# First unit of the decay attention transferred during the last feed-forward chain of the expert attention, into a buffer that both stages share

**Profile.** How to read it: one execution, slowest core, us unless ns; L and a number is a source line. 1 busy time by engine, 2 the same in 40 slices (tenths; PEclk the granted TensorE clock), 3 DMA queues, 4 the chain that set the end, 5 groups by cost and what they waited for, 6 DMA issues and landing times. The chain is left out here.

```text
span 6024.0 us, 72988 instructions
## 1 busy us (share of the span) xinstructions
PE 5419.6 (90%) x25792; PEld 2257.2 (37%) x25792; DVE 4261.4 (71%) x4714; ACT 2550.7 (42%) x2900; POOL 2488.5 (41%) x1169
## 2 busy tenths in 40 slices
PE   7988986899999999999999999958888877887999
PEld 2333333333333344333433343323332222222777
DVE  6999898877777776777677867556667878871222
ACT  5655663232223233322322333225565666675332
POOL 4888887466556655566555546410000000000000
PEclk9999998899999999999999999969998999998999
DMA  4555554011111110101011110021111110100000
GB/s 147 187 184 185 182 188 156 22 38 27 28 25 26 27 35 21 30 20 41 23 27 28 39 27 22 22 53 33 34 38 28 26 25 22 23 1 30 4 4 8
DMA packets 133557, 314.62 MB, mean 52 GB/s; under 512 B 29644, under 2 KB 50516, under 8 KB 132916
## 3 DMA queue, kind: packets, MB, share of 16 engines
q1 hardware_dynamic: 132596, 308.92, 17.8%
q10 hardware_dynamic: 612, 1.03, 0.1%
HBM read 268.05 MB, written 23.86 MB: 48 GB/s over the span
## 5 line engine op out<-in xcount | busy, mean ns | idle before, releaser
L2374 DVE TENSOR_REDUCE n_MX<-ps 128x2 f32<-128x1024 f32 (+1 forms) x896 | 972.7, 1108 | 253.7 <-PE ps L2209 171.2
L1896 POOL TENSOR_TENSOR s_PA<-s_PA,s_TMP 128x1024 f32<-128x1024 f32 x384 | 909.1, 2367 | 317.8 <-ACT s_TMP L1481 290.0
L2314 ACT ACTIVATE n_P<-ps 128x1024 f32<-128x1024 f32 (+2 forms) x896 | 815.9, 932 | 446.1 <-PE ps L2227 225.7
L1481 ACT ACTIVATE s_TMP<-ps 128x1024 f32<-128x1024 f32 x512 | 523.4, 1025 | 1123.3 <-PE ps L1316 1111.6
L766 POOL TENSOR_TENSOR m_PR<-m_HH,m_CS 128x1024 f32<-128x1024 f32 x256 | 606.1, 2384 | 162.5 <-issue 146.9
L1645 DVE TENSOR_REDUCE s_MX<-ps 128x2 f32<-128x1024 f32 x512 | 592.5, 1201 | 4.3 <-PE ps L1299 4.2
L1299 PE MATMUL ps<-s_QF 64*128 64x512 f32 x2048 | 501.8, 607 | 72.3 <-DVE XTB L1637 45.4
L1637 DVE TENSOR_TENSOR XTB<-ps,s_GVJ 128x1024 f32<-128x1024 f32 x256 | 312.9, 1222 | 358.3 <-PE ps L1290 356.3
L1312 PE MATMUL ps<-s_QF 64*128 64x512 f32 x2048 | 552.6, 616 | 5.3 <-DVE s_MX L1645 4.2
L2256 PE MATMUL ps<-n_P,n_VA 128*32 128x512 f32 (+3 forms) x3584 | 531.1, 591 | 18.7 <-ACT n_P L2314 18.3
L543 PE MATMUL ps<-m_PR,ident 128*128 128x512 f32 x1024 | 506.2, 622 | 11.1 <-DVE m_ZS L735 6.5
(11 more groups left out here) (337 smaller groups left out, 7592.6 us busy)
## 6 DMA issues: line engine op xcount, KB each, us to landing
m_CS<-m_rows_c SPq DMA_DIRECT2D x256, 512.0 KB, 3.9
m_BS<-m_rows_c SPq DMA_DIRECT2D x80, 512.0 KB, 5.6
s_WV<-in_s_v SPq DMA_DIRECT2D x32, 512.0 KB, 3.6
s_TA<-XTB SPq DMA_DIRECT2D x256, 64.0 KB, 2.3
s_WO<-in_s_o SPq DMA_DIRECT2D x32, 512.0 KB, 4.0
n_QS<-n_parts SPq DMA_DIRECT2D x192, 64.0 KB
n_KS<-n_parts SPq DMA_DIRECT2D x180, 64.0 KB
n_parts<-n_PT SPq DMA_DIRECT2D x14, 768.0 KB, 3.3
```

Of the source, the lines that this page charges most:

```text
L1481: s.activation(self.P[g % 4], ps, ACT.Exp).then_inc(*r.take(step))
L1896: g.tensor_tensor(PA, PA, P, ALU.add).then_inc(self.add_done, 1)
L2314: s.activation(self.P[(32 * n + 8 * hp + t) % 3][q][:, :, lo:512], ps.rearrange("p (h n) -> p h n", h=2)[:, :, lo:512], ACT.Exp, scale=sca ...
L2374: v.tensor_reduce(self.MX[:, q, :, hp, t], ps.rearrange("p (h n) -> p h n", h=2)[:, :, 0:width], AX.X, ALU.max).then_inc(*r.take(step))
```

**Starting point.**

| | us |
|---|---|
| median of 3 runs | 6028.28 |
| lowest, highest of them | 6021.22, 6040.69 |
| the profiled execution, its own time | 6025.78 |
| its span in the trace | 6024.0 |
| PE busy | 5419.6 (90%) |
| DVE busy | 4261.4 (71%) |
| ACT busy, POOL busy | 2550.7 (42%), 2488.5 (41%) |

**Reference program.**

```
q_rot = _rotate(q, cos, sin)
k_rot = _rotate(k, cos, sin)
scores = einsum('bhqd,bhkd->bhqk', q_rot, k_rot) / sqrt(dh)
decay_bias = -(d_mat / xi) * e_g
scores = where(causal, scores + decay_bias, -inf)
attn = softmax(scores, axis=-1)
out = einsum('bhqk,bhkd->bhqd', attn, v)
```

**Patch.**

`TMP` of the expert attention becomes `c.shared`, which is not given back at the stage's end, and `QS[0]` and `KS[0]` of the next stage are its two halves. A step "d_load" stands in the expert attention's list right behind the last "f_load": SP waits there until the last product with values, the last sum and the bias pieces are done, and issues the 30 transfers of unit 0 (`unit_rows`, the former `load`). So SP and ACT no longer issue them at the start of the next stage. The copy of the values into `VA[0]` on DVE moves from the start of that stage to behind row 18 of unit 0, and waits for `zero_g` 6.

```
+def unit_rows(e, c, W, n, q, k, base, done):
+
+
+    s, g = n // 2, n % 2
+    if n < 3 or 8 <= n < 11:
+        for hh in range(2):
+            at = 64 * hh + base
+            e.dma_start(k[at:at + 3, :, :].bitcast(F32), W["n_ones"]).then_inc(done, 16)
+    if n < 8:
+        for side, dst in enumerate((q, k)):
+            for hh in range(2):
+                src = c.pieces[side, g].rearrange("(p c k) n -> c k p n", c=2, k=12)
+                e.dma_start(dst[64 * hh + 48:64 * hh + 60, :, :], src[hh]).then_inc(done, 16)
+    e.wait_ge(c.parts_out, 32 * (s + 1))
+    for i, (qa, ka) in enumerate(PRODUCTS):
+        for part, dst in ((qa, q), (3 + ka, k)):
+            src = c.parts[s % 2, 64 * g:64 * g + 64, part, :].rearrange("(p c r) n -> c r p n", c=2, r=8)
+            for hh in range(2):
+                at = 64 * hh + 8 * i
+                e.dma_start(dst[at:at + 8, :, :], src[hh]).then_inc(done, 16)
...
@@ -818,6 +843,9 @@
         keep = lambda name, shape, dt=F32: ctx.enter_context(nc.sbuf_tensor(name, shape, dt))
         c.Y, c.wd = keep("Y", [128, NB * NT, D]), keep("wd", [128, 6, 128])
         c.EM, c.small = keep("EM", [128, 6, 128], BF16), keep("small", [128, 4])
+        c.shared = keep("shared", [128, 4096])
+        c.first = [c.shared[:, 2048 * u:2048 * u + 2048].bitcast(BF16).rearrange("p (h n) -> p h n", h=4) for u in range(2)]
+        c.qk_in = [ctx.enter_context(nc.semaphore(f"n_qk_in{u}")) for u in range(3)]
...
-        self.TMP = sb("TMP", [128, 4096])
+        self.TMP = c.shared
@@ -915,8 +943,9 @@
                 next(first, None)
             else:
                 self.turn(m, rows, vs, ahead)
-        for _ in self.ffn(NB - 1):
-            pass
+        for i, _ in enumerate(self.ffn(NB - 1)):
+            if i == 0:
+                out.append(("d_load", 0))
         return out
@@ -1199,6 +1228,11 @@
                 sp.wait_ge(self.t_v, 3 + 2 * (step[2] + 1))
                 for g in range(2):
                     sp.dma_start(c.pieces[step[2], g], self.stripe(step[2], g)).then_inc(c.pieces_out, 16)
+            elif kind == "d_load":
+                sp.wait_ge(self.values_done, 16 * 8 * NB)
+                sp.wait_ge(self.add_done, 7 * 16 * NB)
+                sp.wait_ge(c.pieces_out, 64)
+                unit_rows(sp, c, W, 0, *c.first, 60, c.qk_in[0])
...
-        self.QS = [sb(f"QS{u}", [128, 4, L], BF16) for u in range(3)]
-        self.KS = [sb(f"KS{u}", [128, 4, L], BF16) for u in range(3)]
+        self.QS = [c.first[0], *(sb(f"QS{u}", [128, 4, L], BF16) for u in (1, 2))]
+        self.KS = [c.first[1], *(sb(f"KS{u}", [128, 4, L], BF16) for u in (1, 2))]
...
+        self.qk_in = c.qk_in
...
@@ -2004,11 +2035,13 @@
 
     def order(self):
         self.out = out = []
-        out.extend([("load", 0), ("consts", 0), ("load", 1)])
+        out.extend([("consts", 0), ("load", 1)])
         stream, side = self.stream(), self.source(1)
         count = [len(list(self.rows(n))) for n in range(self.N)] + [0, 0]
         for i in range(count[0]):
             next(stream)
+            if i == 18:
+                out.append(("first_v", 0))
             if i % 3 == 2:
                 next(side, None)
...
             elif kind == "load":
-                self.load(sp, n, (0,) if n == 0 else (0, 1))
+                if n > 2:
+                    r.taken(sp, self.last_col[n - 3])
+                unit_rows(sp, self.c, W, n, self.QS[n % 3], self.KS[n % 3], self.base(n), self.qk_in[n % 3])
...
     def scalar(self, s):
         c, r, n_ = self.c, self.r, self.n
-        self.load(s, 0, (1,))
...
@@ -2331,14 +2341,15 @@
         own.n = c.own_count
         v.memset(self.MX[:, 1, :, :, :], -3e38).then_inc(self.mx_done, 1)
         v.wait_ge(self.mx_done, 1)
-        v.wait_ge(self.zero_g, 1)
-        v.tensor_copy(self.VA[0][:, :, :, 0:8],
-                      c.Y[:, NT:2 * NT, :].rearrange("p t (h r) -> p t h r", h=16)).then_inc(self.va0_done, 1)
         for step in self.steps:
             kind, n = step[0], step[1]
             ps = r.ap(step) if step in r.q else None
             if kind in ("norm", "norm2", "g_norm"):
                 self.layer_norm(v, own, step)
+            elif kind == "first_v":
+                v.wait_ge(self.zero_g, 6)
+                v.tensor_copy(self.VA[0][:, :, :, 0:8],
+                              c.Y[:, NT:2 * NT, :].rearrange("p t (h r) -> p t h r", h=16)).then_inc(self.va0_done, 1)
```

More of the change, by code:

```diff
@@ L810, in stats_scale @@
     v.scalar_tensor_tensor(S[:, 7, :], c.mv[:, :, 0], -1.0, S[:, 6, :], ALU.mult, ALU.mult).then_inc(*done)
+PRODUCTS = [(0, 0), (0, 1), (1, 0), (1, 1), (0, 2), (2, 0)]
+def unit_rows(e, c, W, n, q, k, base, done):
[16 more added lines that the diff above has]
+                e.dma_start(dst[at:at + 8, :, :], src[hh]).then_inc(done, 16)
 class SwitchHead:
@@ L1896, in gpsimd @@
                     g.tensor_tensor(PA, PA, P, ALU.add).then_inc(self.add_done, 1)
-PRODUCTS = [(0, 0), (0, 1), (1, 0), (1, 1), (0, 2), (2, 0)]
 class NarrowAttentions:
@@ L1925, in __init__ @@
         self.glnp = sb("glnp", [128, 2, 128])
-        self.parts, self.pieces, self.parts_out = c.parts, c.pieces, c.parts_out
+        self.parts, self.parts_out = c.parts, c.parts_out
         self.steps = self.order()
@@ L1943, in __init__ @@
             self.loaded[n] = mine + self.loaded.get(n - 3, 0)
-        self.qk_in = [ctx.enter_context(nc.semaphore(f"n_qk_in{u}")) for u in range(3)]
+        self.qk_in = c.qk_in
         for name in ("consts_in", "zero_g", "va0_done", "norm_done", "f_done", "hi_done",
@@ L2108, in sync @@
                                      self.M3[32 * hh:32 * hh + 32, i, :]).then_inc(self.m_in, 16)
[L2110 to L2123, removed]
-                    sp.dma_start(dst[64 * hh + 48:64 * hh + 60, :, :], src[hh]).then_inc(self.qk_in[n % 3], 16)
-        sp.wait_ge(self.parts_out, 32 * (s + 1))
-        for i, (qa, ka) in enumerate(PRODUCTS):
-            for side in sides:
-                part, dst = (qa, 3 + ka)[side], (q, k)[side]
-                src = self.parts[s % 2, 64 * g:64 * g + 64, part, :].rearrange("(p c r) n -> c r p n", c=2, r=8)
-                for hh in range(2):
-                    at = 64 * hh + 8 * i
-                    sp.dma_start(dst[at:at + 8, :, :], src[hh]).then_inc(self.qk_in[n % 3], 16)
     def weights(self, s):
```

**Forecast.** The prediction took unit 0's transfers, which PE waits for at the stage boundary, as the bound. 18.1 gained less 0.43, 2.60, 0.37 and 0 gave 14.7 us off, or 6013.6 against the median 6028.28; range 6003 to 6026.

**After the run.** New time over old: 0.9977, so close to no change.

Over 20 runs of each, the changed kernel's median is 6019.34 us (6010.52 to 6029.94), that of the kernel before 6034.90 (6021.22 to 6043.34). The ratio is 0.9977, interval 0.9971 to 0.9983: **13.9 us or 0.23% faster**, between 10.3 and 17.5 (the two medians themselves lie 15.6 apart). The two profiled executions do not show it: 6025.51 after and 6025.78 before.

What follows compares the result with a forecast made beforehand.

Steps and rivals of the forecast that it cites:

- Gross gain: At the stage boundary, PE's first row product starts at 3961.5 instead of 3979.64: 18.1 us gained.
- The transfers' cover: In the chain ahead of the boundary, unit 0's transfers fill the buffer by 3903, 58 us early, at no cost.
- The clearings hold the scalings: In unit 0's layer norm, POOL's memsets delay DVE: L181 by 0.43 us, L189 by 2.60, eight scalings by 0.37.
- The rival that they hold nothing: At the layer norm, memsets do not delay scalings; only the boundary counts: 18.1 us gained, 6010.2; chance 0.15.
- The copy: Behind row 18, the values' copy fits into DVE's 2.43 us wait for the key side: cost 0, bounds 0 and 1.5.
- The clock: For PE's query and key side products, no change: 0 us, bounds 3.6 less to 4.4 more for two blocks.
- The sum: Over the whole kernel, 18.1 - 0.43 - 2.60 - 0.37 - 0 = 14.7 us off the profiled execution.
- The time: Whole kernel at 6013.6 us, against the median 6028.28 of the runs shown.
- the same distance still there at the stage's end: Sign of being right: the lead of about 14.7 us behind the norm remains at the end of the stage.
- the rival of the clock: Later in the stage, PE running at 1.2 GHz takes the gain back: 6033.3 us, slower than before; chance 0.08.

Runs made afterwards that it cites:

- load at the end: Changed kernel with SP holding the 30 early transfers until the last sum of the feed-forward chain; 6036.52 us, ratio 1.0000 to the kernel before.
- copy alone again: Second run of the kernel before with only the values' copy moved behind row 18; the first run's median was 6029.12 us against 6032.75, ratio 0.9998.

**Why the prediction was right, and where it missed.**

**Gross gain: right in kind, and measured on a good execution.** PE starts at the boundary, 12.93 after its last work (forecast 13); the first row moved by 18.2 against the profile shown. But the place it moved from is not fixed: 18.2, 21.1, 21.3 and 21.8 in four executions with the transfers at the stage's start. The 18.1 was the low end of that, and the sum named no spread for it.

**The transfers' cover: held, though the transfers took longer.** 11.3 us of issuing (forecast 12.1), but 21.9 to the last packet, where the forecast called 18.3 the price in company and had the buffer full by 3903: it was 3909.3. Of the 58 us to spare 55 were left, so nothing hung on it. From the end of the last products with values to DVE's memset it is 76.9 before and 77.0 after, so the chain above them lost at most 0.1. That they would cost their full price without the cover is what load at the end shows.

**The clearings hold the scalings: right, the terms a little large.** L181 0.36 (forecast 0.43), L189 2.33 (2.60), the eight scalings 0.08 (0.37): 2.8 instead of 3.4. Moving the clearings took the 2.8 away, two more clearings added 6.2 to the scalings. The rival that they hold nothing falls. By the rule of the Trainium skill ("SBUF — State Buffer", section "SBUF: two separate sides") each small clearing could have got between two scalings, 0.74 in all and 14.3 in the sum; the trace shows 0.08: the three ran in one piece from 3974.82 to 3975.57, and the scalings began only at 3975.02.

**The copy: right.** 0.85, with 0.30 of it POOL's L2467; DVE's wait for the key side behind it is 1.66 where it was 2.43. Alone it changes no median.

**The clock: taken as 0, it cost 0.7 on the path, inside its bounds.** The query products took 5.68 (4.79 in the first profile of the kernel before, not the 5.77 taken for either block), the key products 6.22 (5.77): 1.35 more. The products for the values, which the prediction left out, gave 0.63 back (3.15 instead of 3.78). The step that missed is the sentence that the change alters nothing ahead of the products: the norm held by the clearings does, and without the hold they take 3.67 and 5.10. The 3.67, most of it seen at a granted clock of 1.00, is also less than the 3.96 set as the least for eight. So the clearings cost 5.2 at the mark, of which the prediction saw 3.4.

**The sum** was 14.7; the mark shows 14.6 against the first profile, 18.0 to 18.2 against the second. At unit 3 the two profiles of each give 10.2 to 14.2, and the runs 13.9. That 14.7 and 14.6 agree so closely is partly luck: 0.6 too much for the clearings and 0.7 too little for the clock cancel, and the profile that was shown had the earliest first row of the four.

**The time** came out 5.7 above the forecast, because the kernel before did: its median over 20 runs is 6034.90, not 6028.28 of 3. By the ratio, 0.9977 of the latter is 6014.4. The prediction noted that the profiled execution lay 2.5 under that median; it lay 9.1 under the one of 20.

**The test that failed:** "the same distance still there at the stage's end". In the two profiles it has shrunk from 14.6 to 3.3 there, and taken at its word this would have spoken for the rival of the clock, which was to give 6033.3. That is excluded by the runs, and the second profile of the changed kernel still has 10.4 at the same place.

**What to carry to other kernels.**

At a boundary where every engine waits for the others, move the transfers that the first product needs into the last serial chain ahead of it, with the whole time of issuing and landing to spare: here 10.9 us of issue held all engines when it came too late, and the last packet ended 19 to 23 us behind the first issue. Whatever filled the time that is freed then meets the new work, so look for the other engine's long instructions (here POOL's clearings) that ran beside the wait, and move them behind the short serial steps that they hold. Set a trace's lead at a mark close to the change against the medians of many runs; the spans of two single executions differed here by 0.3 where the kernels differ by 14.

**What the runs showed that was not expected.**

- The transfers at the start of a stage landed 18.2 to 21.8 us behind it in four executions, with the same instructions, issued within 0.8 us of the same time; without the company of later ones, 14.6. Issued by SP alone, and not by SP and ACT together, the 30 took 19 to 23 us to the last packet in seven profiles.
- Scalings and clearings by turns: with two clearings in a row on POOL, two scalings stood until the first was over (3974.3), ended when the second had begun, and two more stood until that was over (3977.9), so that eight scalings (2.14 alone) took 8.38 across 7.11 us of clearing.
- A wait of 2.8 us in front of the query products made them 2.0 us longer and the key products 1.1, by the clock that was granted where they then fell. The query products took 3.67 or 3.68 where PE started from the boundary and the norm was not held (four profiles), and 5.55 to 5.93 where it was held (three). The place alone does not settle it: with the transfers at the stage's start they took 4.78 to 4.99 in four profiles and 6.38 in a fifth, copy alone again. Why the clock is granted where it is was not settled.
